# An eight-core transformer kernel: Q's first weights as a load of their own, and another layout of q for the table products

### Which function is being tuned?

```
def block_one(x):                       # WS = 14, HD = 16
    xn  = layer_norm(x) * norm1_w + norm1_b
    win = windows(pad(xn), 14)
    q, k, v = split(win @ qkv_w + qkv_b)
    attn  = (q * HD ** -0.5) @ k.T
    rel_h = einsum('bhwc,hkc->bhwk', q, Rh)     # Rh[h, k] = rel_pos_h[h - k + 13]
    rel_w = einsum('bhwc,wkc->bhwk', q, Rw)
    out = softmax(attn + rel_h[..., :, None] + rel_w[..., None, :]) @ v
    x = x + unwindow(out @ proj_w + proj_b)
    return x + gelu(layer_norm(x) @ fc1_w + fc1_b) @ fc2_w + fc2_b   # (norm has its own weights)
def block_two(x):                       # the same with one 16x16 window, HD = 48, and wq, wk, wv apart
    ...
```

### What was edited?

1. `wqkv0` is laid out by kind (q, k, v) and comes in three loads of 192 KB, each with its own semaphore, in place of one of 576 KB.
2. ACT makes the high part of q's weights as soon as they are there, ahead of splitting the normed input; DVE makes their low part (first chunk) before its share of the normed input, and the second chunk before the input's low parts.
3. ACT's second position table (`tab0w`) goes behind the weights of v, and its copy of the padded keys (`KR0`, 128x1176) goes behind the third group of k, just ahead of the first move of position terms.
4. In the first norm POOL takes one power of both token halves in place of two.
5. In the second attention `Q1W`, the float32 q which the table products and POOL's low part read, is stored [token, group] and not [group, token]. The 96 moving columns of a table product lie in one run for the row table and in 16 runs of 6 for the column table; before they were 6 runs of 16, and single elements 16 apart. ACT writes `Q1W`, and POOL reads it, with a step of 6 elements; ACT and DVE read the position terms from PSUM in the new order.

```diff
--- before.py
+++ after.py
@@ -143,7 +143,7 @@
 
 
         with ExitStack() as first:
-            wqkv0 = sb("wqkv0", [P, 2, 3 * C], F32, first)
+            wqkv0 = sb("wqkv0", [P, 3, 2, C], F32, first)
             w0qk_high, w0qk_low = (sb(n, [P, 2, 2, HEADS, REP0, D0], F32R, first) for n in ("w0qk_high", "w0qk_low"))
             w0v_high, w0v_low = (sb(n, [P, 2, C], F32R, first) for n in ("w0v_high", "w0v_low"))
             wproj0 = sb("wproj0", [P, NG0, C], F32, first)
@@ -166,7 +166,7 @@
         wq1_high = sb("wq1_high", [P, 2, PAIRS * P], F32R)
         wv1_high = sb("wv1_high", [P, 2, HEADS * D1], F32R)
         fc1_high.append(sb("fc1_1_high", [P, 2, MLP], F32R))
-        Q1W = sb("Q1W", [P, PAIRS, T])
+        Q1W = sb("Q1W", [P, T, PAIRS])
         Q1H, Q1L, K1H, K1L = (sb(n, [P, PAIRS, T], F32R) for n in ("Q1H", "Q1L", "K1H", "K1L"))
         rel1_table = [sb("rel1_table_h", [P, H, HALF]), sb("rel1_table_w", [P, W, HALF])]
         rel1 = sb("rel1", [P, PAIRS, T], F32R)
@@ -177,7 +177,7 @@
         hT = sb("hT", [P, NM, T])
 
 
-        ld = {n: sem(f"ld_{n}") for n in ("x", "pack", "wqkv0", "hot", "l0", "fc1_0", "fc2_0", "wq1", "wk1", "wv1",
+        ld = {n: sem(f"ld_{n}") for n in ("x", "pack", "wq0", "wk0", "wv0", "hot", "l0", "fc1_0", "fc2_0", "wq1", "wk1", "wv1",
                                           "l1", "fc1_1", "fc2_1", "ln")}
         done = [sem(n) for n in ("x1_done", "x2_done", "x3_done", "x4_done")]
         out_done = sem("out_done")
@@ -313,7 +313,7 @@
                 return NT * c + t
 
             def dve_xhat(self, dve):
-                dve.wait_ge(self.rstd, NT)
+                dve.wait_ge(self.rstd, 1)
                 for t in range(NT):
                     nc.vector.tensor_scalar(xhat[:, t, 0:P], x[:, t, 0:P], lnag[:, t, 0:1], lnrs[:, t:t + 1],
                                             ALU.subtract, ALU.mult).then_inc(self.xhat, 1)
@@ -321,6 +321,10 @@
                     nc.vector.tensor_scalar(xhat[:, t, P:].rearrange("p (a c) -> p a c", a=2),
                                             x[:, t, P:].unsqueeze(1).broadcast_to([P, 2, CB]), lnag[:, t, 0:1],
                                             lnrs[:, t:t + 1], ALU.subtract, ALU.mult).then_inc(self.xhat, 1)
+
+            def pool_rstd(self, pool):
+                pool.wait_ge(self.eps, NT)
+                nc.gpsimd.tensor_tensor(lnrs[:], lnve[:], mhalf[:].broadcast_to([P, NT]), ALU.pow).then_inc(self.rstd, 1)
 
             def dve_run(self, dve, between):
                 for step in (self.dve_stats, self.dve_aggregate, self.dve_eps):
@@ -609,12 +613,11 @@
                     if i % 2:
                         pe.wait_ge(self.k_out, (i + 1) // 2)
                     dst = self.rel_bank(i)
-                    q = self.q_whole.rearrange("p g (r c) -> p g r c", c=W)
                     for l in range(LPB):
                         line = LPB * i + l
                         window = self.window - 1 - line % self.window
                         cols = slice(l * PAIRS * W, (l + 1) * PAIRS * W)
-                        for table, moving in enumerate((q[:, :, line, :], q[:, :, :, line])):
+                        for table, moving in enumerate(self.q_lines(line)):
                             rows = slice(HALF * table, HALF * (table + 1))
                             mm = nc.tensor.matmul(dst[rows, cols], self.tables[table][:, window, :], moving, start=True, stop=True)
                     mm.then_inc(self.rel, 1)
@@ -631,8 +634,8 @@
                 src = self.rel_bank(i)[rows, 0:LPB * PAIRS * W]
                 dst = tile[rows].rearrange("p g (r c) -> p g r c", c=W)
                 if table == 0:
-                    return dst[:, :, LPB * i:LPB * (i + 1), :], src.rearrange("p (l g c) -> p g l c", l=LPB, g=PAIRS)
-                return dst[:, :, :, LPB * i:LPB * (i + 1)], src.rearrange("p (l g r) -> p g r l", l=LPB, g=PAIRS)
+                    return dst[:, :, LPB * i:LPB * (i + 1), :], src.rearrange(f"p ({self.rel_order}) -> p g l n", l=LPB, g=PAIRS)
+                return dst[:, :, :, LPB * i:LPB * (i + 1)], src.rearrange(f"p ({self.rel_order}) -> p g n l", l=LPB, g=PAIRS)
 
             def act_rel(self, act, i):
 
@@ -656,6 +659,8 @@
 
             def act_front(self, act):
                 for step, i in self.FRONT:
+                    if (step, i) == ("r", 0):
+                        self.act_pads(act)
                     (self.act_k if step == "k" else self.act_rel)(act, i)
 
             def dve_front(self, dve):
@@ -688,8 +693,12 @@
                 self.q_part, self.q_done, self.k_part, self.k_out = (sem("a0_" + k) for k in
                                                                      ("q_part", "q_done", "k_part", "k_out"))
                 self.xgath, self.gath = sem("a0_xgather"), sem("a0_gather")
-                self.q_whole, self.window, self.tables, self.table_done = Q0[:].bitcast(F32), WS, rel0_table, table0_done
+                self.window, self.tables, self.table_done, self.rel_order = WS, rel0_table, table0_done, "l g n"
                 self.rel_low_part, self.rel_tile = rel0_part, rel0
+
+            def q_lines(self, line):
+                q = Q0[:].bitcast(F32).rearrange("p g (r c) -> p g r c", c=W)
+                return q[:, :, line, :], q[:, :, :, line]
 
             UNITS_PER_GROUP = GH0 + 2
 
@@ -842,6 +851,10 @@
                     mm = nc.tensor.matmul(self.V_BANKS[2][0:NREM, 0:C], xr[:, xp, :], w, start=(i == 0), stop=(i == 4))
                 mm.then_inc(self.v, 1)
 
+            def act_pads(self, act):
+                act.wait_ge(kpad_done, 3)
+                nc.scalar.copy(KR0[:, :, 0:N0], kpad[:].unsqueeze(2).broadcast_to([P, PAIRS, N0]).bitcast(F32)).then_inc(pads_done, 1)
+
             def dve_late_v(self, dve):
                 dve.wait_ge(zeros_done, 2)
                 places = (V0[:, 0, :, 0:D0], QT), (V0[:, 1, :, 0:D0], QT), (VR0[:, :, 0:D0], NREM)
@@ -887,8 +900,16 @@
                 self.ahead, self.project_after = 3, 2
                 self.q_out, self.q_done, self.q_low = (sem(n) for n in ("a1_q_out", "a1_q_done", "a1_q_low"))
                 self.k_high, self.k_out = sem("a1_k_high"), sem("a1_k_out")
-                self.q_whole, self.window, self.tables, self.table_done = Q1W, H, rel1_table, table1_done
+                self.window, self.tables, self.table_done, self.rel_order = H, rel1_table, table1_done, "l n g"
                 self.rel_low_part, self.rel_tile = rel1_part, rel1
+
+            def act_pads(self, act):
+                pass
+
+            def q_lines(self, line):
+
+                q = Q1W[:].rearrange("p (r c) g -> p r c g", c=W)
+                return q[:, line, :, :], q[:, :, line, :]
 
             def tiles(self, u):
                 return NT, P, T
@@ -964,7 +985,7 @@
 
             def act_q(self, act, g):
                 act.wait_ge(self.qk, g + 1)
-                nc.scalar.activation(Q1W[:, g, :], bank[g][:, 0:T], ACT.Identity, bias=pcol("qb1", g)).then_inc(self.q_out, 1)
+                nc.scalar.activation(Q1W[:, :, g], bank[g][:, 0:T], ACT.Identity, bias=pcol("qb1", g)).then_inc(self.q_out, 1)
 
             def dve_q(self, dve, g):
                 dve.wait_ge(self.q_out, g + 1)
@@ -1011,7 +1032,7 @@
             def pool_front(self, pool):
                 for g in range(PAIRS):
                     pool.wait_ge(self.q_done, g + 1)
-                    nc.gpsimd.tensor_tensor(Q1L[:, g, :], Q1W[:, g, :], Q1H[:, g, :].bitcast(F32), ALU.subtract).then_inc(self.q_low, 1)
+                    nc.gpsimd.tensor_tensor(Q1L[:, g, :], Q1W[:, :, g], Q1H[:, g, :].bitcast(F32), ALU.subtract).then_inc(self.q_low, 1)
 
         a0, a1 = Attention0(), Attention1()
         m0 = Mlp(0, ACT.Gelu, lambda t: (done[0], t + 1), done[1])
@@ -1029,14 +1050,15 @@
 
 
         def w0qk_source(c, kind):
-            return wqkv0[:, c, kind * C:(kind + 1) * C].rearrange("p (h d) -> p h d", d=D0).unsqueeze(2)\
+            return wqkv0[:, kind, c, :].rearrange("p (h d) -> p h d", d=D0).unsqueeze(2)\
                 .broadcast_to([P, HEADS, REP0, D0])
 
         @block.sync
         def _(sp):
             sp.dma_start(x[:], x_view).then_inc(ld["x"], 16)
             sp.dma_start(pack[:], a["pack"]).then_inc(ld["pack"], 16)
-            sp.dma_start(wqkv0[:], a["wqkv0"]).then_inc(ld["wqkv0"], 16)
+            for kind, name in enumerate(("wq0", "wk0", "wv0")):
+                sp.dma_start(wqkv0[:, kind], a["wqkv0"][:, kind]).then_inc(ld[name], 16)
             sp.dma_start(hot_whole[:], a["hot"]).then_inc(ld["hot"], 16)
             sp.dma_start(wproj0[:], a["wproj0"]).then_inc(ld["l0"], 16)
             sp.dma_start(fc1[0][:], a["fc1_0"]).then_inc(ld["fc1_0"], 16)
@@ -1066,7 +1088,7 @@
             a0.norm.pool_rstd(pool)
 
             pool.wait_ge(w0_high_done, 5)
-            nc.gpsimd.tensor_tensor(w0v_low[:], wqkv0[:, :, 2 * C:], w0v_high[:].bitcast(F32), ALU.subtract).then_inc(w0v_low_done, 1)
```

(41 more changed lines are left out.)

### What did one profiled run look like?

How to read it: one execution, slowest core, us unless ns; L and a number is a source line. 1 busy time by engine, 2 the same in 40 slices (tenths; PEclk the granted TensorE clock), 3 DMA queues, 4 the chain that set the end, 5 groups by cost and what they waited for, 6 DMA issues and landing times.

```text
span 124.0 us, 2459 instructions; the slowest of 8 cores (122.5 to 124.0 us)
## 1 busy us (share of the span) xinstructions
PE 105.7 (85%) x885; PEld 89.4 (72%) x885; DVE 83.2 (67%) x213; ACT 78.1 (63%) x202; POOL 65.0 (52%) x89
## 2 busy tenths in 40 slices
PE   0035999987978989889997999999999999897991
PEld 0025999866755867568995999889868776495990
DVE  5579874789777687397948494899587675367002
ACT  3699497986979588448952477889487371004810
POOL 8400809928958276039985099906666381015000
PEclk9999999999999999999999999999999999999999
DMA  4799997897100000000000000000000000000001
GB/s 114 155 325 320 327 297 153 291 331 274 77 3 0 5 0 0 5 0 0 0 0 0 5 0 3 0 5 0 0 3 5 0 0 0 0 0 0 5 0 63
DMA packets 2732, 8.57 MB, mean 69 GB/s; under 512 B 288, under 2 KB 1184, under 8 KB 2720
## 3 DMA queue, kind: packets, MB, share of 16 engines
q1 hardware_dynamic: 2720, 8.42, 22.2%
HBM read 8.22 MB, written 0.20 MB: 68 GB/s over the span
## 4 chain that ended last, share of the span: by engine, by line
PE 65%; DVE 14%; ACT 7%; DMA 6%; POOL 3%; issue 3%; SPq 1%; DVEq 0%; ACTq 0%
PE bank L364 21%; PE bank L396 6%; DMA wqkv<-in_wqkv 6%; PE bank L619 6%; PE bank L941 5%; PE bank L520 5%; PE bank L930 5%; PE bank L916 4%; ACT rel_part L644 4%; PE bank L753 4%; PE bank L923 3%; DVE xhat L253 2%; PE bank L770 2%; DVE lnst L221 1%; PE bank L726 1%
## 5 line engine op out<-in xcount | busy, mean ns | idle before, releaser
L508 POOL TENSOR_TENSOR probs<-probs,rsum 112x448 f32<-112x448 f32 (+2 forms) x30 | 25.1, 848 | 15.3 <-DVE rsum L947 9.7
L467 ACT ACTIVATE probs<-bank,nmax 112x224 f32<-112x224 f32 (+1 forms) x48 | 21.5, 467 | 4.3 <-DVE nmax L454 4.3
L454 DVE TENSOR_REDUCE nmax<-bank 112x2 f32<-112x448 f32 (+2 forms) x30 | 17.6, 600 | 2.7 <-PE bank L923 2.5
L234 POOL TENSOR_TENSOR lnrs<-lnve,mhalf 128x1 f32<-128x1 f32 x8 | 4.7, 595 | 15.2 <-DVE lnve L229 15.2
L651 DVE TENSOR_TENSOR rel<-bank,rel_part 64x384 fp32r<-64x384 f32 x16 | 8.9, 555 | 5.0 <-ACT rel_part L644 4.7
L644 ACT ACTIVATE rel_part<-bank,pack 64x384 fp32r<-64x384 f32 x16 | 10.0, 622 | 2.6 <-PE bank L619 1.9
L295 ACT CAST xnH<-bank 128x256 fp32r<-128x256 f32 x6 | 1.9, 375 | 15.2 <-PE bank L288 15.2
L288 PE MATMUL bank<-pack,xhat 128*128 128x128 f32 x16 | 3.9, 345 | 7.5 <-DVE xhat L318 6.5
L488 ACT COPY PT<-bank 112x448 f32<-112x448 f32 (+1 forms) x10 | 5.6, 556 | 7.3 <-PE bank L930 4.6
L467 ACT ACTIVATION_READ_ACCUMULATOR probs<-bank,nmax 112x1 f32 (+1 forms) x48 | 10.1, 211 | 0.0
L488 DVE COPY PT<-bank 128x512 f32<-128x512 f32 (+1 forms) x14 | 9.0, 652 | 0.3 <-PE bank L753 0.2
(11 more groups left out here) (170 smaller groups left out, 332.9 us busy)
## 6 DMA issues: line engine op xcount, KB each, us to landing
fc<-in_fc SPq DMA_DIRECT2D x2, 768.0 KB, 16.8
fc<-in_fc SPq DMA_DIRECT2D x2, 576.0 KB, 21.0
wk<-in_wk SPq DMA_DIRECT2D x1, 768.0 KB, 13.8
wq<-in_wq SPq DMA_DIRECT2D x1, 768.0 KB, 14.6
hot_whole<-in_hot SPq DMA_DIRECT2D x1, 672.0 KB, 8.9
wqkv<-in_wqkv SPq DMA_DIRECT2D x1, 576.0 KB, 6.9
wv<-in_wv SPq DMA_DIRECT2D x1, 576.0 KB, 15.2
wo<-in_wo SPq DMA_DIRECT2D x1, 576.0 KB, 22.4
```

What stands on the lines that cost most here:

```text
L454: nc.vector.tensor_reduce(nmax[0:view.shape[0], u % RING, 0:view.shape[1]], view, AX.X, ALU.max, negate=True)\
L467: nc.scalar.activation(probs[u % PROBS][0:rows, t, 0:cols], view[:, t, :], ACT.Exp, bias=nmax[0:rows, u % RING, t:t + 1], accum_out=esum[0 ...
L508: nc.gpsimd.tensor_tensor(view, view, scale.broadcast_to(list(view.shape)), ALU.mult).then_inc(self.scaled, 1)
```

### What were the times without the change?

| | us |
|---|---|
| time, median of 3 runs | 125.65 (125.46 to 125.98) |
| profiled execution, its own time | 125.75 |
| span of its slowest core (all: 122.5 to 124.0) | 124.0 |
| PE, DVE, ACT, POOL busy | 105.7, 83.2, 78.1, 65.0 |
| load of `wqkv0`, issue to landing | 6.9 |

### Did it help?

Run time went down by 1.7%.

The changed kernel took 123.55 us (median; 123.35 to 124.45, 4 runs) beside 125.67 (125.46 to 125.98) of the kernel before in the same comparison: ratio 0.9832, 95% interval 0.9804 to 0.9859, or 2.1 us less. The profiled execution's slowest core spans 121.6 us, after 124.0.

What follows compares the result with a forecast made beforehand. The prediction took the start as bound by the weights, then by waits through ACT, and the second attention's table products by PE. Its sum was 125.65 - 1.1 (start) - 0.1 (layout) = 124.45, predicted as 124.5 us, range 123.7 to 125.5.

Steps and rivals of the forecast that it cites:

- 1.1 us for the first: Start: the moves of position terms begin near 19.3 in place of 20.40 us, taking 1.1 us off the path.
- 0.1 for the second: Second attention: the new layout of q was given a gain of 0.1 us.
- the table products take the same columns and passes whatever their layout: Second attention: table products cost the same columns and passes in either layout, so the layout gets only 0.1 us.
- PE sets the pace in the second attention's front: Second attention, at the table products: PE was taken as the limit, leaving 0.1 us for the layout.
- The way to end slower: Second attention: step-6 writes double ACT's six 482 ns q copies, outlasting the keys' products by 2.3 us; about 126.8 us; slower 0.10.
- a landing of Q's 192 KB near 5.5 us: Start: Q's weights, loaded alone, land near 5.5 us; both high parts are done near 7.1, the low one near 8.1.
- PE's first product at 8.1: Start: PE begins about 2.4 us earlier than its 10.55 us, once the low part is done near 8.1.
- the moves of position terms at 19.3: Start, on ACT: these moves begin near 19.3 us in place of 20.40, and all behind shifts with them.
- ACT 1.1 and 0.5 us earlier: Start: ACT reaches its first q copy about 1.1 us earlier, and gains half a microsecond more with PE ahead.
- The copy of the padded keys: Start, on ACT directly ahead of the moves: it takes 1.17 us where ACT was idle for only 0.87 us.

### Why was the prediction right in direction and too small?

**The main cause of the measured outcome.** The time fell by 2.1 us (ratio 0.9832) for two reasons. With the new start alone (Q's weights as a load of their own, and the new order on ACT and DVE) the kernel was 1.3 us faster (ratio 0.9900, 0.9869 to 0.9930). The rest, 0.9832 / 0.9900 = 0.9931 or about 0.9 us, is the layout of q in the second attention, where 64 table products were busy for 2.9 us in place of 5.5. The forecast had 1.1 us for the first and 0.1 for the second. The two profiled executions add up without a rest: the slowest core's span fell by 2.4 us (124.0 to 121.6), of which 1.54 lie ahead of the second attention's first q product (67.94 and 66.40) and 0.86 between it and the end of the position products of its second pair of heads.

**The step that failed: "the table products take the same columns and passes whatever their layout".** The columns and passes are the same, the rate isn't. A pair of products, one on each half of the array's columns, came every 0.17 us before and every 0.08 after. With the old layout kept, and only the column table's products reading runs of 16 elements in place of single ones 64 bytes apart, the 64 products were busy for 2.86 us and the kernel was another 1.1% faster (0.9791 beside 0.9900). With the new layout kept, and the row table's products reading single elements 24 bytes apart, they took 5.8 us again. So it is the moving operand's reading of single separate float32 elements that halves the rate of the pairs; with runs of 6, 16 or 96 neighbours none was slow. The trace of before held the sign of it: of two products of equal size issued together, the column table's showed 343 ns and the row table's 266, and the prediction passed over it. The row table's line there, 64 to 86 us, by form (count | busy us, mean ns of one | idle before):

```profile
L619 PE MATMUL bank<-Q1W,rel_table_h 128*64 128x96 f32 x32 | 4.7, 266 | 0.0
```

The Trainium skill ("Advanced Engine Details and Errata", SBUF Cachelines) states that SBUF is read in lines of 16 bytes and that two hits on a line are needed for full performance; these runs agree at 24 and 64 bytes, and no run here tried a step below 16 bytes.

**Why 2.6 us of products became 0.9 of time.** The prediction said that PE sets the pace in the second attention's front, and in the kernel before it did: the chain of waits was PE throughout. But with products twice as fast the limit moved. In the changed kernel PE waits 0.36 us before the table products, for the high part that DVE makes behind ACT's last copy of q, and 1.30 us for the last move of position terms; the eight moves on ACT follow each other every 0.60 us, 4.8 in all, and the layout does nothing for them. The stage, from the first q product of the second attention to the end of the position products of the second pair of heads, became 0.86 us shorter, from 16.09 to 15.23; behind it the kernels with and without the layout take the same time, 40.0 us on the slowest core.

**The way to end slower, stepped writes on ACT, was real and too large.** ACT's copies of q with a step of 24 bytes went from 482 to 753 ns each, and one followed the other every 0.55 us in place of 0.38. That was forecast as a doubling that would cost 2.3 us. With runs read and nothing written in steps the stage was 0.42 us shorter than the changed kernel's, so that is its price. POOL's stepped reads, 864 ns in place of 736, showed no cost: no engine's wait is put down to them.

**The start: near in size, with errors of opposite sign.** Forecast were a landing of Q's 192 KB near 5.5 us, PE's first product at 8.1 and the moves of position terms at 19.3. Measured in the slowest core's trace were 6.73, 8.93 and 18.9, against 8.65, 10.55 and 20.4 before. So the landing came 1.2 us later than forecast, and the moves all the same 0.4 us earlier. From the landing to the moves the forecast had 13.8 us; measured were 12.1, on each of the eight cores. That the forecast's 1.1 us is near the 1.3 of the start alone is in part luck; the prediction's own terms (ACT 1.1 and 0.5 us earlier, 0.3 of it lost to the copy of the padded keys) would add up to 1.3, too.

The landing: the load took 5.0 us from issue, a third of the bytes in nearly three quarters of the 6.9 us. It is the third load in the queue, behind 192 KB and 156.5 KB; the first, of the same size, landed 2.9 us after its issue in the same execution, so about 2.1 of the 5.0 us go with standing third (an estimate from these two loads). The Trainium skill ("SBUF — State Buffer", The DMA setup-cost knee) gives every transfer a fixed part of about 2 us; no run here separates it.

The order: behind PE's start, ACT's queue mattered more than PE. ACT was never idle from 9.86 us to its last move of position terms, so PE's late start cost little there. In the kernel before, ACT waited 0.87 us for PE ahead of these moves, and the slowest core was one on which PE's products kept their first, slow pace (one every 0.21 us in place of 0.12) until 16.9 us; a core with the fast pace from 13.6 us on began the moves 1.5 us sooner. The new order takes that off the path. That it is needed, and not only the early load, shows in the kernel with three loads and the old order, which gained only 0.4 us (ratio 0.9968, 0.9947 to 0.9989).

**The copy of the padded keys**, 1.2 us of ACT's time directly ahead of the moves, was said to take part of the gain back, 0.3 us beyond ACT's idle time. With the copy left out the moves of position terms began at 18.69 us in place of 18.86, and were then released by PE; over the eight cores they came 0.1 to 0.6 us sooner. The direction holds and the size fits; the kernel's time is too uncertain to confirm it (0.9733, 0.9659 to 0.9807).

**What stays open.** The start and the layout alone sum to 1.75 us by their ratios, 0.4 less than both together, within the intervals. In the traces the gap lies in the start: Q's weights were taken up at 7.38 us on the slowest core of the kernel with the start alone, and at 6.75 in the changed kernel, by the same program. How much of the start's gain is the merged power on POOL, and how much each move in ACT's queue, was not tried apart; on the changed kernel's slowest core the transposes of the normed input, which need it, were over by 7.24 us and ACT came to them at 8.22, so there it was not what the start waited for. Why the rise of PE's pace comes at such different times on different cores is not shown.

### What carries over to other kernels?

Look at the innermost step of a product's moving operand before calling its time a matter of columns: two products of one shape with different means are the sign. When the slow one is mended, count the engines that consume its results, for their pace is what is left. An early load is worth little until the engine that takes it up has nothing queued ahead of it. And where the slowest core sets the time, compare the cores of one trace: what differs between them names the wait that sets it.

### What did the runs show of the hardware that was not expected?

- Moving float32 elements one by one, 24 or 64 bytes apart, in 32 of 64 products of 96 columns: all 64 busy for 5.8 and 5.5 us; with runs of 6 or more in all of them: 2.9 us. One slow product of a pair that shares the array slows the other's turn as well (a pair every 0.17 us in place of 0.08).
- ACT writing float32 to SBUF with a step of 24 bytes: 753 in place of 482 ns for 256 elements. Four of the eight moves of position terms came to read PSUM with such a step in place of neighbours; the mean of the eight stayed the same on ACT (578 beside 576 ns) and on DVE (556 and 556).
- In the start, products of 256 columns first followed each other every 0.21 us and later every 0.12, which is 1.2 columns per ns at first and 2.1 later, while the granted clock reads 1.00 in both stretches. In the slowest cores the pace rose near 16.9 us before and near 13 after. In the other cores it rose between 13.6 and 15.7 before and between 11.3 and 14.5 after, so this too varies between cores.
